# VectorE turns the routed tiles and their inner layer, in place of TensorE

### What is the reference?

```python
shared = jax.nn.silu(x @ sw1.T) * (x @ sw3.T) @ sw2.T
...
top_p, top_i = jax.lax.top_k(probs, K)          # K = 2 of E = 8
...
u = jnp.einsum('bsd,ehd->bseh', x, ew1)
v = jnp.einsum('bsd,ehd->bseh', x, ew3)
h = jax.nn.silu(u) * v
eo = jnp.einsum('bseh,edh->bsed', h, ew2)
return shared + jnp.einsum('bsed,bse->bsd', eo, gates)
```

### Which lines change?

In the routed steps `turn_x` and `turn_h` move from TensorE to VectorE. VectorE transposes blocks of 32 x 32 in place, so the rest of a 128 x 128 transposition is made in two ways. For the rows, the tile is loaded by four DMAs, which put the four column chunks of each 32 rows beside each other in one quarter of the partitions; a single transpose then reads with a stride of four columns, and the input rows of the weights, of the router and of the shared tiles' transposes are reordered to match. For the inner layer, sixteen transposes each take one quarter of 32 partitions and write into another, 6 x 32 columns each, from SBUF to a pair of PSUM banks. The tail of the inner layer (42 columns, three times) is now laid out as 3 x 32, 3 x 10 and 2 columns of zeros behind the rest; ScalarE repeats it with two instructions in place of one. High and low part of the inner layer are taken by one instruction each for the whole pair of banks, in all steps. The order of work on VectorE and ScalarE in the routed steps is changed. For the shared steps the inner layer is still turned by TensorE.

```diff
@@ scalar @@
+        def load_rows(m):
+            for b in range(QUARTERS):
+                src = io["slots"][bass.ds(m * P, P), b * P:(b + 1) * P]
+                act.dma_start(xg[b * Q:(b + 1) * Q, :].rearrange("t (a c) -> t a c", c=P),
+                              src.rearrange("(a t) c -> t a c", t=Q)).then_inc(x_in, 16)
...
         def h_high(s):
-            for q, (a, b) in enumerate(((0, 4), (4, 6))):
-                act.wait_ge(h_turned, 2 * s + q + 1)
-                nc.scalar.activation(hT[0][:, a:b, :], hturn_bank[q][:, 0:(b - a) * P].rearrange("p (k n) -> p k n", k=b - a),
-                                     ACT.Copy).then_inc(h_hi, 1)
+            act.wait_ge(h_turned, s + 1)
+            if not isinstance(s, int) or s:
+                act.wait_ge(down_done, s)
+            nc.scalar.activation(hT[0][:, :, :], hturn, ACT.Copy).then_inc(h_hi, 1)
 
         def iteration(s, up=True, turn=True, down=True, routed_down=False, loop=None):
+            if down and by_vector(s - 1):
+
+                h_high(s - 1)
             for c in range(3):
                 if up:
                     if c == 0 and down:
-                        act.wait_ge(h_turned, 2 * s)
+                        act.wait_ge(h_turned, s)
                     silu(s, c)
                     if c == 1:
                         repeat_tail(s)
-                if c == 0 and down:
+                if c == 0 and down and not by_vector(s - 1):
                     h_high(s - 1)
...
@@ tensor @@
-        def turn_x(s):
-            if comes_turned(s):
-                return
-            pe.wait_ge(x_in, 16 * s)
-            if not isinstance(s, int) or s:
-                pe.wait_ge(x_lo, s)
-            for k in range(KD):
-                mm = nc.tensor.transpose(xturn_bank[:, k * P:(k + 1) * P], xg[:, k * P:(k + 1) * P], ident[:, :])
-            mm.then_inc(x_turned, 1)
...
         def turn_h(s):
+            if by_vector(s):
+                return
...
             up(s, 0, buf)
-            turn_h(s - 1)
             up(s, 1, buf)
             up(s, 2, buf)
-            turn_x(s + 1)
             pe.wait_ge(split, need_down)
             down(s - 1, buf_before, out_ready, r)
...
@@ vector @@
+        def turn_h(s):
+
+            if not by_vector(s):
+                return
+            dve.wait_ge(h_done, 3 * s + 3)
+            dve.wait_ge(tail_ready, 2 * s + 2)
+            for a in range(QUARTERS):
+                for b in range(QUARTERS):
+                    last = nc.vector.transpose(
+                        hturn[b * Q:(b + 1) * Q, :, a * Q:(a + 1) * Q],
+                        hid[a * Q:(a + 1) * Q, HT:].rearrange("p (k n) -> p k n", n=P)[:, :, b * Q:(b + 1) * Q])
+            last.then_inc(h_turned, 1)
...
+        def turn_x(s):
+
+            if comes_turned(s):
+                return
+            dve.wait_ge(x_in, loads_until(s))
+            nc.vector.transpose(xturn_bank[:, :].rearrange("p (k a t) -> p a k t", k=KD, a=QUARTERS),
+                                xg[:, :].rearrange("p (a d k) -> p a k d", a=QUARTERS, k=KD)).then_inc(x_turned, 1)
...
         def iteration(s, up=True, turn=True):
-            if up:
+            if up and not by_vector(s - 1):
                 mult(s, 0)
             h_low(s - 1)
+            if up and by_vector(s - 1):
+                mult(s, 0)
+            if up and by_vector(s - 1):
+                mult(s, 1)
+            if turn:
+                turn_x(s + 1)
+            if up and not by_vector(s - 1):
+                mult(s, 1)
             if up:
-                mult(s, 1)
                 mult(s, 2)
             if turn:
                 x_low(s + 1)
+            if up:
+                turn_h(s)
```

More of the change, by code:

```diff
@@ L38 @@
 WIDTH = DOWN_AT + (HC + 1) * D
-UP_PIECES = [(c, min(D, DOWN_AT - c), P) for c in range(0, DOWN_AT, D)]
-PIECES = UP_PIECES + [(DOWN_AT + j * D, D, P if j < HC else 3 * HT) for j in range(HC + 1)]
+UP_PIECES = [(c, min(D, DOWN_AT - c)) for c in range(0, DOWN_AT, D)]
+PIECES = UP_PIECES + [(DOWN_AT + j * D, D) for j in range(HC + 1)]
 NP, NU = len(PIECES), len(UP_PIECES)
@@ L55, in load_piece @@
 def load_piece(io, keep, sp, version, piece):
-    e, (c0, cols, rows_) = ORDER[version], PIECES[piece]
+    e, (c0, cols) = ORDER[version], PIECES[piece]
     if c0 < DOWN_AT:
         src = io["w_up"][e, :, c0:c0 + cols]
-    elif rows_ == P:
+    else:
         src = io["w_down"][e, :, (c0 - DOWN_AT) // D, :]
-    else:
-        src = io["w_downt"][e, :, :]
     n = version * NP + piece
-    sp.dma_start(keep["places"][0:rows_, place(n)[0], 0:cols], src).then_inc(keep["piece_in"][n % RING], 16)
+    sp.dma_start(keep["places"][:, place(n)[0], 0:cols], src).then_inc(keep["piece_in"][n % RING], 16)
 def part(keep, q, buf, piece):
-    c0, n, rows_ = PIECES[piece]
-    return keep["w"][0:rows_, buf, 1 - q if piece == NP - 1 else q, c0:c0 + n]
+    c0, n = PIECES[piece]
+    return keep["w"][:, buf, 1 - q if piece == NP - 1 else q, c0:c0 + n]
 def raw(keep, n):
-    c0, cols, rows_ = PIECES[n % NP]
-    return keep["places"][0:rows_, place(n)[0], 0:cols]
+    return keep["places"][:, place(n)[0], 0:PIECES[n % NP][1]]
 ORDER = [E] + list(range(E)) + [E]
@@ L101 @@
 AT_TOP = AT_END + 2560
+Q = 32
+QUARTERS = P // Q
+REST = HT - Q
+PAD = Q - 3 * REST
 CHUNK = 4 * P
@@ L565, in tensor @@
                 for k in range(KD):
-                    last = nc.tensor.transpose(xn_bank[:, k * P:(k + 1) * P], xn[:, i % 2, k * P:(k + 1) * P], ident[:, :])
+                    last = nc.tensor.transpose(xn_bank[:, k * P:(k + 1) * P],
+                                               xn[:, i % 2, :].rearrange("p (n k) -> p k n", k=KD)[:, k, :],
+                                               ident[:, :])
                 last.then_inc(xn2_turned, 1)
@@ L719, in route_and_feed_forward @@
     tri, cst = keep["tri"], keep["cst"]
-    hid = sb("hid", [P, 2 * HT + HID], AT_Z)
-    hT = [sb("hT_hi", [P, HC + 1, P], AT_Z + 3072, F32R), sb("hT_lo", [P, HC, P], AT_END, F32R)]
+    hid = sb("hid", [P, HID + P], AT_Z)
+    hT = [sb("hT_hi", [P, HC + 1, P], AT_XT, F32R), sb("hT_lo", [P, HC, P], AT_END, F32R)]
     small = sb("small", [P, 5, TILES], AT_Z + 6144)
@@ L734, in route_and_feed_forward @@
     sign_rows, lo_rows = keep["sign_rows"], keep["lo_rows"]
-    tail_rows = cst[0:3 * HT, E + E * THR + ROUTED + 2:E + E * THR + ROUTED + 3]
-    up_bank, hturn_bank, xturn_bank, down_bank, rank_bank = banks[0:3], banks[3:5], banks[5], banks[6], banks[7]
+    tail_rows = cst[:, E + E * THR + ROUTED + 2:E + E * THR + ROUTED + 3]
+    up_bank, xturn_bank, down_bank, rank_bank = banks[0:3], banks[5], banks[6], banks[7]
+    hturn = keep["pair"][:, 0:(HC + 1) * P].rearrange("p (k n) -> p k n", n=P)
     split_other, split, up_done, cst_in = keep["split_other"], keep["split"], keep["up_done"], keep["cst_in"]
@@ L757, in comes_turned, with loads_until, by_vector @@
         return isinstance(s, int) and shared_tile[s] is not None
+    def loads_until(s):
+        if not isinstance(s, int) or shared_tile[s] is None:
+            return 16 * (FIRST - 1) + 16 * QUARTERS * (s - FIRST + 1)
+        return 16 * s if s < FIRST else 16 * (s - ROUTED) + 16 * QUARTERS * ROUTED
+    def by_vector(s):
+        return not isinstance(s, int) or FIRST <= s <= FIRST + ROUTED - 2
     def x_source(s):
@@ L865, in scalar @@
     def scalar(act):
+        def load_rows(m):
[3 more added lines that the diff above has]
+                              src.rearrange("(a t) c -> t a c", t=Q)).then_inc(x_in, 16)
         def load_x(s, loop=None):
             if loop is not None:
-                act.dma_start(xg[:, :], io["slots"][bass.ds(loop * P, P), :]).then_inc(x_in, 16)
+                load_rows(loop)
                 return
@@ L878, in load_x @@
                 act.wait_ge(x_lo, s)
-            src = io["slots"][(s - FIRST) * P:(s - FIRST + 1) * P, :] if i is None else \
-                io["xn2T"][i].rearrange("p k n -> p (k n)")
-            act.dma_start(xg[:, :], src).then_inc(x_in, 16)
+            if i is None:
+                load_rows(s - FIRST)
+            else:
+                act.dma_start(xg[:, :], io["xn2T"][i].rearrange("p k n -> p (k n)")).then_inc(x_in, 16)
         def x_high(s):
             if comes_turned(s):
-                act.wait_ge(x_in, 16 * s)
+                act.wait_ge(x_in, loads_until(s))
             else:
@@ L930, in silu @@
             act.wait_ge(up_done, 3 * s + c + 1)
-            nc.scalar.activation(hid[:, 2 * HT + h0:2 * HT + h0 + n], up_bank[c][:, 0:n], ACT.Silu).then_inc(silu_done, 1)
+            nc.scalar.activation(hid[:, h0:h0 + n], up_bank[c][:, 0:n], ACT.Silu).then_inc(silu_done, 1)
         def repeat_tail(s):
             act.wait_ge(h_done, 3 * s + 1)
-            nc.scalar.activation(hid[:, 0:2 * HT].rearrange("p (r h) -> p r h", h=HT),
-                                 hid[:, 2 * HT:3 * HT].unsqueeze(1).to_broadcast([P, 2, HT]),
```

(77 more changed lines are left out.)

### What does the profiler show before the change?

How to read it: one execution, slowest core, us unless ns; L and a number is a source line. 1 busy time by engine, 2 the same in 40 slices (tenths; PEclk the granted TensorE clock), 3 DMA queues, 4 the chain that set the end, 5 groups by cost and what they waited for, 6 DMA issues and landing times.

```text
span 891.8 us, 14998 instructions
## 1 busy us (share of the span) xinstructions
PE 874.0 (98%) x4622; PEld 770.3 (86%) x4623; DVE 364.9 (41%) x772; ACT 265.9 (30%) x585; POOL 372.6 (42%) x463
## 2 busy tenths in 40 slices
PE   6999989999999999999999999999999999999997
PEld 5888879897888888888888888888888888888886
DVE  5443687885574432222222222222222222223674
ACT  4454423334333322222222222222222222222221
POOL 2011022222056377593915939292490670003470
PEclk9999999999999999999999999999999999999999
DMA  8971413443359744362623626262361431113482
GB/s 330 392 305 60 138 47 133 149 135 139 109 194 304 265 129 141 102 173 83 183 71 96 182 82 183 64 182 92 90 187 49 122 97 47 47 48 109 131 292 105
DMA packets 67530, 129.06 MB, mean 145 GB/s; under 512 B 7996, under 2 KB 10172, under 8 KB 67496
## 3 DMA queue, kind: packets, MB, share of 16 engines
q1 hardware_dynamic: 45576, 82.68, 29.3%
q10 hardware_dynamic: 16800, 29.17, 9.8%
q0 software_dynamic: 5120, 16.78, 5.6%
HBM read 87.18 MB, written 41.42 MB: 144 GB/s over the span
## 4 chain that ended last, share of the span: by engine, by line
PE 94%; DVE 3%; issue 1%; ACT 1%; DMA 0%; POOL 0%; ACTq 0%; DVEq 0%
PE bank L140 46%; PE bank L1003 21%; PE bank L465 5%; PE bank L993 4%; PE bank L555 3%; PE bank L488 3%; PE bank L474 2%; PE bank L973 2%; PE bank L451 2%; PE bank L1005 1%; PE bank L458 1%; PE bank L578 1%; PE bank L443 1%; DVE stats L600 1%; PE bank L566 1%
## 5 line engine op out<-in xcount | busy, mean ns | idle before, releaser
L140 PE MATMUL bank<-w,xT_hi 128*128 (+2 forms) x1320 | 299.5, 369 | 0.0
L140 PEld LDWEIGHTS bank<-w,xT_hi 128*128 128x128 f32 x1320 | 248.8, 188 | 23.7
L1081 DVE TENSOR_TENSOR hid<-hid,bank 128x228 f32<-128x228 f32 x165 | 64.6, 392 | 398.5 <-ACT hid L931 398.3
L823 POOL TENSOR_TENSOR w<-places,w 128x512 fp32r<-128x512 f32 (+2 forms) x136 | 174.4, 1286 | 0.7
L1003 PE MATMUL bank<-w,hT_hi 128*128 (+1 forms) x550 | 172.1, 394 | 0.0
L140 PE MATMUL bank<-w,xT_lo 128*128 (+2 forms) x660 | 168.4, 377 | 0.9 <-DVE xT_lo L1090 0.9
L931 ACT ACTIVATE hid<-bank 128x228 f32<-128x228 f32 x165 | 59.6, 361 | 340.3 <-PE bank L140 177.1
L813 POOL CAST w<-places 128x512 fp32r<-128x512 f32 (+1 forms) x128 | 77.5, 613 | 165.0 <-POOLq L849 149.2
L140 PEld LDWEIGHTS bank<-w,xT_lo 128*128 128x128 f32 x660 | 120.1, 189 | 14.0 <-DVE xT_lo L1090 1.0
L1003 PEld LDWEIGHTS bank<-w,hT_hi 128*128 128x128 f32 x550 | 103.4, 188 | 21.7
L1003 PE MATMUL bank<-w,hT_lo 128*128 (+1 forms) x275 | 111.4, 405 | 1.7 <-DVE hT_hi L1085 1.7
(11 more groups left out here) (141 smaller groups left out, 950.2 us busy)
## 6 DMA issues: line engine op xcount, KB each, us to landing
places<-in_w_up SPq DMA_DIRECT2D x100, 256.0 KB
places<-in_w_down SPq DMA_DIRECT2D x50, 256.0 KB
slot_rows<-zeros SPq DMA_DIRECT2D x13, 768.0 KB, 11.5
xg<-slot_rows ACTq DMA_DIRECT2D x39, 256.0 KB, 2.7
routed_rows<-out_sb ACTq DMA_DIRECT2D x39, 256.0 KB, 2.1
x_landing<-in_x SPq DMA_DIRECT2D x16, 256.0 KB, 8.5
places<-in_ctxT SPq DMA_DIRECT2D x4, 1024.0 KB, 12.3
places<-in_x SPq DMA_DIRECT2D x16, 256.0 KB, 2.8
```

The source lines that it names most:

```text
L140: mm = nc.tensor.matmul(keep["banks"][c][:, 0:n], xT[a][:, k, :], moving, start=(g == 0 and k == 0), stop=(g == 2 and k == KD - 1))
L823: nc.gpsimd.tensor_tensor(part(keep, 1, version % 2, piece - 1), raw(keep, n), part(keep, 0, version % 2, piece - 1).bitcast(F32), ALU.sub ...
L1081: nc.vector.tensor_tensor(u, u, up_bank[c][:, n:2 * n], ALU.mult).then_inc(h_done, 1)
```

### What were the times without the change?

| what | value |
|---|---|
| time, median of three runs | 893.06 us (892.83 to 893.97) |
| the profiled execution: time, span | 893.59 us, 891.8 us |
| PE busy, whole span | 874.0 us (98%) |
| DVE, ACT, POOL busy | 364.9, 265.9, 372.6 us |
| 680 to 850 us: PE, DVE, ACT busy of 170 us | 170.00, 54.36, 42.78 us |
| DVE product with silu, 128x228 (L1081), mean | 392 ns |
| DVE low part of x, 128x512 (L1090), mean | 692 ns |
| ACT silu (L931), mean | 361 ns |
| ACT high part of the inner layer (L894), 512 and 256 columns | 593 and 390 ns |
| DVE low part of the tail (L1085), 126x128, mean | 343 ns |
| load of one routed tile (L869, L881), to landing | 2.7 us |

### What did the forecast say?

TensorE was taken to bound the routed steps; 16.8 + 25.1 = 41.9 us removed leaves steps of about 11.15 us and 851.2 us in all, plus 2 us for eviction and seams: 853 us, range 847 to 885.

### Faster or slower?

New time over old: 0.9703, so faster.

The changed kernel takes 866.64 us (median of 4 runs, 865.8 to 867.71) beside 892.97 us; the ratio is 0.9703, with a 95% interval of 0.9687 to 0.972. The change makes the kernel 26.3 us faster, where 40 us were forecast.

What follows compares the result with a forecast made beforehand.

Steps and rivals of the forecast that it cites:

- Where the change acts, and what it removes: Routed steps on TensorE: removing the row and inner-layer transposes sheds 0.43 and 0.66 us a step, 41.9 us in all.
- VectorE fits: Routed steps: VectorE's loop takes 10.3 us with waits, under TensorE's 11.15; the split at 9.8 us leaves 1.3 us margin.
- the slope of elementwise evictions: VectorE evictions of 281 ns for 128 columns and 692 ns for 512: 1.07 ns an element, used to price transposes.
- VectorE's loop was put at 10.3 us: Three products 1.2, x low 0.7, sixteen transposes 5.6, ScalarE wait 0.9, h low with tail 1.2, row turn 0.7 us.
- The split was taken to be due when the down product is due on the array: In a routed step the inner layer is split at 9.8 us, the next down product due at about 11.1 us.
- The quarter loads: Row tile DMAs, one load taking 2.7 us in the old kernel, are issued nearly a step ahead.
- The 2 us added for the single, later eviction and the loop's seams: Allowance of 2 us for the eviction in steps that stay on TensorE and for the seams of the loop.
- The strongest way to the other side: VectorE fp32 transposes at half rate, 0.55 us each: its loop 14.0 us, kernel about 960 us; slower had chance 0.13.
- The milder form of it: VectorE transposes at 0.45 us each: routed steps of 11.9 us, kernel about 880 us.

### Why was the prediction right in its direction and too high in its gain?

- **Where the change acts, and what it removes** (TensorE bounds the routed steps; the ten transposes cost 0.43 + 0.66 us a step, 41.9 us in all): right. The one routed step outside the hardware loop went from 11.80 to 11.17 us. With the inner layer put back on TensorE and only the rows on VectorE the step was 11.81 us instead of 12.26 and the kernel took 876.3 us, which is the rows' share and no more.
- **The step that failed: VectorE fits, and the split (high and low part of the turned inner layer) comes 1.3 us before it is due.** The term that was mis-sized is the transposes. By the slope of elementwise evictions the sixteen of the inner layer were put at 5.6 us and the row turn at 0.7; they took 6.42 and 1.11 us. With two of the sixteen left out, the fourteen took 5.61 us, what all sixteen had been given, and the step was 11.16 us and the kernel 853.9 us, close to the 853 us that were forecast. Two ways in which the longer work reached TensorE were not seen, or seen wrongly.
  - *VectorE's loop was put at 10.3 us.* It is 11.47 us, longer than the 11.16 us of TensorE's instructions. Besides the transposes, the ring holds ScalarE's copy of the turned rows, 0.6 us between the row turn and its low part, which the sum left out; in return the third of the three products, 0.4 us, falls into that wait and costs nothing, and the split took 1.0 us where 1.2 were put. With the measured transposes in it the prediction's own sum would be 11.5 us: that these other terms nearly cancel is luck.
  - *The split was taken to be due when the down product is due on the array.* It is due 1.4 us earlier. TensorE's sequencer handles the down product, the loop's branch and four register loads one after another before it can hand out the next up product: 5.17 us from the split to the next up product, where the array needs 3.7 us for the down product. In the kernel before, the split ended 3.0 us before the down product started, and all this lay behind running matmuls.
- **Main cause of the measured outcome.** The transposes left TensorE (a step would be 11.16 instead of 12.26 us), but two chains of nearly the same length, either of them enough, hold the loop at 11.48 us. One is VectorE's ring with its waits for ScalarE, 11.47 us. The other goes over two steps, 22.95 us: 17.78 us from the start of an up product to the split of its inner layer, then 5.17 us through TensorE's sequencer to the next up product but one. With the row turn moved ahead of the split, into VectorE's wait, only the second chain was left and the kernel took 865.3 us; with two register loads moved ahead of the down product only the first, 865.2 us; with both, 853.9 us and a step of 11.16 us. As changed it took 866.6 us. With two of the sixteen transposes left out, which shortens both chains at once, it took 853.9 us. A fixed cost of turning the loop is excluded by this last run, in which TensorE's program is unchanged and the hole is gone. That VectorE's traffic slows TensorE is excluded by the run with both edits, in which VectorE does all of its work.
- **By the Trainium skill**, "Advanced Engine Details and Errata", section "Sequencer and Instruction Queues", a sequencer reads its instructions in order, pushes those for the engine into a queue and executes control instructions itself. The trace agrees: 3.7 us lie between handing out the last down matmul (595.5) and the next up product (599.2). The same section lists that other engine instructions can be read and queued while a control instruction executes; here none was handed out in those 3.7 us, as the up product's stand behind the loads in the program.
- **The quarter loads** (one load of 2.7 us today, issued nearly a step ahead): right. A quarter lands in 1.9 us, and the row turns wait 1.2 us in all over 39 tiles.
- **The 2 us added for the single, later eviction and the loop's seams**: in the profiled execution 4.7 us went outside the loop's steps 12 to 46, and little of it is what the prediction named. Step 11 lost 1.3 us by the second chain: the split ended late, and the up product came 5.19 us after it, although the profile names GpSimd's split of the weights. The single eviction cost 0.35 us once, in the last step (2.83 us from the transposes to the down product instead of 2.47), and nothing in the other steps that stay on TensorE, 11.80 us before and after. The last step lost another 1.55 us with a granted clock of 0.54 from 858 to 861.5 us; in five of the six variants it took 6.65 us without that. The step ahead of it took 12.45 instead of 11.81 us, as VectorE waited 1.83 us for gathered rows ahead of the split; in the variants it took 11.79 to 12.39. The 0.9 us at the start are not explained: over the variants the first down product reached its last matmul between 237.85 and 239.01 us, beside 239.07 as changed and 238.15 before, whatever the granted clock. None of these three was tested.
- **The strongest way to the other side** (transposes at half that rate, 0.55 us each): it did not happen. The milder form of it did: the transposes came at 0.40 us each, between the 0.35 that were reckoned and the 0.45 for which the prediction gave 880 us. An added transpose of 0.29 us lengthened the step by 0.27 us and the kernel to 874.7 us, so nothing was left to take it up.

### What carries over to other kernels?

Before moving work to an idle engine, add up its whole ring, the waits for the engine that it alternates with included, and price a new instruction well above the slope of a different one when the margin is a tenth. Follow each chain until it closes, over two steps if need be, and divide by the steps. A result that TensorE needs is due when its sequencer has to go on, not when the array runs dry: in a loop, branch and register loads behind the wait count too, and loads that do not depend on the result belong ahead of it. A releaser that the profile names, but that ended well before the wait did, is not the cause. When an experiment closes one hole and the time stays, look for a second chain of the same length and close both at once.

### What did the runs show of the hardware?

- A register load on TensorE's sequencer is some 0.8 us: 0.3 us for the load, the rest register operations around it. A branch of the loop took 0.215 us (median).
- Transposes of 32 partitions by 192 fp32 columns from SBUF to PSUM took 389 ns each and followed each other at 0.40 us, without overlap; there each one writes another quarter of the partitions than the one before. The added seventeenth, which reads and writes the same quarter as the one behind it, was followed at 0.29 us in all 38 steps. Whether the quarter is the reason was not tested. A 128x512 transpose read with a stride of four columns took 1.11 us, beside 0.69 us for an elementwise instruction of that size.
- The Trainium skill, "VectorE: DVE Perf Modes", section "The three transpose paths", says that VectorE transposes in blocks of 32 x 32 only and gives SBUF as its destination. The first is how this kernel uses it; in the second the measurement differs: `pair<-hid` writes PSUM, at the 389 ns above.
- A chain that is only just too long need not stretch each step alike: with the row turn first, steps of 11.16 and 11.78 us alternated for the whole loop, as the chain closes over two of them.
